# A graph network kernel on one core: table gathers over 128 partitions instead of 125

## The chip, the cores and the metric

One core of a Trainium2 chip runs the whole program in one launch. The metric is device time in microseconds. The profile is one execution, recorded by the hardware profiler.

## The reference

50,000 nodes with 96 features, 12,500 edges sorted by destination. Each of four layers normalizes the rows, applies relu, runs a graph convolution and adds the result to x:

```python
h = jnp.maximum(_layernorm(x), 0.0)
x = x + gcn_twice(h)            # h[src] * norm summed at dst, two rounds, with weights
x = x + sage_twice(h)           # mean over x[src] at dst, two rounds
x = x + gated_messages(h)       # MLP over (h[src], edge_attr) summed at dst, node MLP, layer norm
# fourth layer: 16 rounds
for _ in range(16):
    h_neighbors = segment_sum(norm * h[row], col)
    h = 0.9 * h_neighbors + 0.1 * x
x = x + h
```

(`h` is taken anew from x ahead of each layer.) All nodes need the node-wise work. Only nodes with an incoming edge need sums over edges.

## The kernel before, in words

**Tiling.** The program works on tiles of P = 125 rows, one row per partition: 12,500 edges are T = 100 tiles, KT = 20 tiles are a block, CH = 4 tiles a chunk, so there are DC = 25 chunks. EQ holds one 125x125 matrix per tile, which sums the edges of a destination on TensorE.

**A round.** A round fetches the 100 tiles of source rows from a table in DRAM, sums them, and writes the next table. The gather (L609, on GpSimd's queue) is one indirect DMA per tile: 125 indices in column t of sidx pick 125 rows of 96 floats (384 B), which land in M, a ring of SLOTS = 20 tiles of 128 floats per partition. The wait on s_seg ahead of each chunk keeps a gather from overwriting a slot that TensorE still reads. TensorE multiplies EQ by M into PSUM (`seg_tile`, L952), DVE adds the result to HD (`arrive`, L1823 and L1825), and SyncE (SP) writes HD to the table in six groups (`table_rows`, by way of `wide`, L396 and L397). GpSimd waits for all six groups of a table (s_tb) before the next round's first gather. A gather raises its semaphore by 16, and TensorE waits for a whole chunk (`landed`), in the last chunk for each tile.

**The stages.** First come loads, 201 gathers of input rows (L583 and L588), a map of nodes (L593 and L598) and the source rows' own layers. Five rounds follow with other work between; four of them gather from a table (`gather(tab[k], k)`). Then a loop of two turns with 8 rounds each runs the 16 rounds of the last layer. Beside those rounds run the node-wise layers for all 50,000 nodes, in 10 pairs of blocks: ScalarE loads x (LX) and stores the output, TensorE, ScalarE and DVE compute. The order on each engine is written out by hand: `steps` on TensorE and DVE calls `sums` at fixed places, which issues so many tiles of the round's work. At the end GpSimd scatters the finished rows (L630).

**What the change touches.** M and its view R (the first 1920 floats of each of 125 partitions, a buffer of zeros and later an output buffer), sidx (int32, 125 x 100, written once on DVE from the map, 20 columns at a time), the gather in `gather`, and the memsets at the start of DVE's program (L1326 to L1328).

Of the kernel before, what the change touches and what calls it, by code (L numbers as in the profile page):

```python
# [5 lines left out]
I32 = mybir.dt.int32  # L6
# [2 lines left out]
AX = mybir.AxisListType.X  # L9

P = 125
F = 96
FE = 32
NN = 50000
NE = 12500
T = NE // P
KT = 20
CH = 4
NC = KT // CH
EB = T // KT  # L20
NB = NN // P // KT
SLOTS = 20
LO = 112
T1 = T + 1
SROW = P * T1
STEPS = 16
# [5 lines left out]
WN = ["W1", "W2", "WR1", "WL1", "WR2", "WL2", "MW1", "MW2", "GW1", "UA", "UB", "UW2"]  # L32
WC = {n: i * F for i, n in enumerate(WN)}
GW2 = len(WN) * F
BC = {n: GW2 + 1 + i for i, n in enumerate(["b1", "s1", "mb", "gb", "ub"])}
# [5 lines left out]
def gnn_kernel(nc, x, edges, ew, dst_rows, attr, wts, lnp, ident_in, place, out):  # L41
    ctx = ExitStack()
    with ctx:
        def sb(name, shape, dt=F32):
            return ctx.enter_context(nc.sbuf_tensor(name, shape, dt))

        def sem(name):
            return ctx.enter_context(nc.semaphore(name))
# [4 lines left out]
        V, A, PE = nc.vector, nc.scalar, nc.tensor  # L53

        EQ = sb("EQ", [P, T, P])
        XD = sb("XD", [P, T1, F])
        HD = sb("HD", [P, T1, F])
        M = sb("M", [P, SLOTS, F + FE])
        LX = [sb(f"LX{i}", [P, KT, F]) for i in range(2)]
        LH = [sb(f"LH{i}", [P, KT, F]) for i in range(2)]  # L60

        R = M[:].rearrange("p s f -> p (s f)")[:, 0:KT * F].rearrange("p (k f) -> p k f", k=KT)
        HT = sb("HT", [F + 1, 3, CH * P])
        UT = sb("UT", [F + 1, 3, CH * P])
        TE = sb("TE", [128, 2, CH * P])
# [18 lines left out]
        mrow = sb("mrow", [P, T1, 2])  # L84
        mg = mrow[:, 0:T, :]
        slotf = sb("slotf", [P, T])
        sidx = sb("sidx", [P, T], I32)
        didx = sb("didx", [P, T1], I32)
        HB = sb("HB", [T, 2, F])
        AB = sb("AB", [T, 2, T])  # L90
# [49 lines left out]
        s_slot = sem("s_slot")  # L140
# [132 lines left out]

        S_OUT = [LX[1], R]

# [27 lines left out]
        def tiles(c):  # L303

            return range(c * CH, c * CH + CH) if c < DC else range(T, T1)
# [9 lines left out]
        def group_of(c):  # L315

            return min(c // NC, 4) if c < DC - 1 else NG - 1
# [15 lines left out]
        def unit(rnd, c):  # L333

            return rnd * UN + c
# [58 lines left out]
        def wide(q, dst, src, done):  # L394

            q.dma_start(dst[0:LO], src[0:LO]).then_inc(done, 16)  # L396
            q.dma_start(dst[LO:P], src[LO:P]).then_inc(done, 16)  # L397
# [23 lines left out]
        def _(sp):  # L421
# [31 lines left out]
            for k in range(2):  # L453
                wide(sp, nm[:, k * 400:(k + 1) * 400], R.rearrange("p k f -> p (k f)")[:, 0:400], s_mapz)

# [26 lines left out]
            def first_messages(c):  # L482
                k = c % NC * CH
                if c >= NC:
                    sp.wait_ge(s_seg, unit(0, c - NC) + 1)
                wide(sp, M[:, k:k + CH, 0:F], tabS[0][:, c * CH:(c + 1) * CH, :], s_m0[c % NC])

            def attributes(c):
                k = c % NC * CH
                if c >= NC:  # L490
                    sp.wait_ge(s_seg, unit(4, c - NC) + 1)
                wide(sp, M[:, k:k + CH, F:F + FE], attr[:, c * CH:(c + 1) * CH, :], s_attr[c % NC])

# [50 lines left out]
            for s in range(n_slots("l2")):  # L544
                seg_c, _, _, b_c, *_ = slot_at("l2", s)
                if seg_c in ENDS[:5]:
                    layer_rows("l2", seg_c)
                if seg_c is not None and seg_c + NC < DC:
                    attributes(seg_c + NC)
                for b in range(1, NG):  # L550
                    if b_c == ENDS[b]:
                        residual(b - 1)
                        start_rows(b - 1)
# [24 lines left out]
        @block.gpsimd  # L578
        def _(gp):
            gp.wait_ge(s_const, 16 * 15)  # L580

            for t in range(T):
                gp.indirect_dma_start(HD[:, t, :], None, x,  # L583
                                      bass.IndirectOffsetOnAxis(ei[:, 0, t:t + 1], 0)).then_inc(s_xs[t // KT], 16)
            gp.wait_ge(s_eq, T // SB)
            for t in range(T1):
                rows = ei[:, 1, t:t + 1] if t < T else bidx[:]
                gp.indirect_dma_start(XD[:, t, :], None, x, bass.IndirectOffsetOnAxis(rows, 0))\  # L588
                    .then_inc(s_xd[group_of(t // CH)], 16)
            gp.wait_ge(s_deg, 1)  # L590
            gp.wait_ge(s_mapz, 64)
            for t in range(T1):
                gp.indirect_dma_start(nmap, bass.IndirectOffsetOnAxis(didx[:, t:t + 1], 0),  # L593
                                      mrow[:, t, :], None, bounds_check=NN - 1, oob_is_err=False)\
                    .then_inc(s_maps, 16)
            gp.wait_ge(s_maps, 16 * T1)
            for t in range(T):
                gp.indirect_dma_start(mg[:, t, :], None, nmap,  # L598
                                      bass.IndirectOffsetOnAxis(ei[:, 0, t:t + 1], 0)).then_inc(s_mapg[t // KT], 16)

            def gather(table, rnd, turn=None):

                for c in range(DC):
                    n = unit(rnd, c - NC if c >= NC else c - NC - 1) + 1
                    gp.wait_ge(s_seg, n if turn is None else turn.at(s_seg, GROUP * UN, n))
                    gp.sem_inc(s_turn, 1)
                    for t in tiles(c):
                        done = s_g[c % NC] if c < DC - 1 else s_gl[t % CH]
                        gp.indirect_dma_start(M[:, t % SLOTS, 0:F], None, table,  # L609
                                              bass.IndirectOffsetOnAxis(sidx[:, t:t + 1], 0)).then_inc(done, 16)  # L610

            gp.wait_ge(s_slot, EB)
            for k in range(1, 5):
                for b in range(NG):
                    gp.wait_ge(s_tb[b], 32 * k)
                gather(tab[k], k)

            with gp.Fori(0, STEPS // GROUP) as r:
                turn = Turn(gp, r)
                for i in range(GROUP):  # L620
                    for b in range(NG):
                        gp.wait_ge(s_tb[b], turn.at(s_tb[0], GROUP * 32, 32 * (5 + i)))
                    gp.sem_inc(s_turn, 1)
                    gather(tab[5 + i % 2], 5 + i, turn)
            for lane in range(2):
                gp.wait_ge(s_hl[lane], 32 * (NB // 2 + 1))
            for b in range(NG):
                gp.wait_ge(s_res, b + 1)
                for t in range(*GROUPS[b]):
                    gp.indirect_dma_start(out, bass.IndirectOffsetOnAxis(didx[:, t:t + 1], 0),  # L630
                                          HD[:, t, :], None, bounds_check=NN - 1, oob_is_err=False)\
                        .then_inc(s_out, 16)
            gp.wait_ge(s_out, 16 * T1)
# [17 lines left out]
        def _(act):  # L651
# [194 lines left out]
            def scale(g, ch):  # L846
# [7 lines left out]
                for t in tiles(ch):  # L854
                    last = A.activation(M[:, t % SLOTS, 0:F], M[:, t % SLOTS, 0:F], ACT.Copy, scale=wgt[:, t:t + 1])
                last.then_inc(s_sc, 1)
# [64 lines left out]
        def _(pe):  # L921
# [17 lines left out]
            def edge_tile(rnd, k):  # L939

                return PE.matmul(PS[unit(rnd, DC) % 2][0:T, 0:F], LAST[:, k, :], M[:, (T - CH + k) % SLOTS, 0:F],
                                 start=(k == 0), stop=(k == CH - 1))
# [271 lines left out]
        def _(dve):  # L1214
# [109 lines left out]
                return v.unsqueeze(2).broadcast_to([P, n, F])  # L1324

            V.memset(HT[F:F + 1, :, :], 1.0)  # L1326
            V.memset(R, 0.0).then_inc(s_zero, 1)
            V.memset(UT[F:F + 1, :, :], 1.0).then_inc(s_init, 1)  # L1328
            dve.wait_ge(s_const, 16 * 15)
# [65 lines left out]
            for b in range(T // SB):  # L1395
                dve.wait_ge(s_bc[b], 32)
                for k in range(SB):
                    t = b * SB + k
# [260 lines left out]
            def place_rows(b):  # L1659


                at = slice(b * KT, b * KT + KT)
                has, own, at1 = ef[:, 3, at], ef[:, 2, at], slot1[:, at]
                dve.wait_ge(s_mapg[b], 16 * KT)
                V.tensor_scalar(has, mg[:, at, 0], 1.0, None, ALU.min)
                V.tensor_scalar(own, at1, -1.0, -float(SROW), ALU.mult, ALU.add)
                dve.drain()
                V.tensor_tensor(own, own, has, ALU.mult)
                V.tensor_tensor(wgt[:, at], mg[:, at, 1], has, ALU.subtract)
                dve.drain()  # L1670
                V.tensor_tensor(own, own, mg[:, at, 0], ALU.add)
                V.scalar_tensor_tensor(out=wgt[:, at], in0=wgt[:, at], scalar=1.0, in1=wcol[:, at], op0=ALU.add,
                                       op1=ALU.mult)
                dve.drain()
                V.tensor_tensor(own, own, at1, ALU.add)
                V.tensor_tensor(wgt[:, at], wgt[:, at], outw[:, at], ALU.mult)
                dve.drain()
                V.tensor_scalar(own, own, float(SROW - 1), None, ALU.add)
                dve.drain()
                V.tensor_copy(sidx[:, at], own).then_inc(s_slot, 1)  # L1680

            LN_D = S_STAT
            assert c.stat == LN_D
# [241 lines left out]
```

## Time and profile before

| | us |
|---|---|
| median of 3 runs | 4427.55 (4415.44 to 4439.21) |
| profiled execution, time | 4419.23 |
| profiled execution, span | 4417.1 |
| GpSimd (POOL) busy | 3135.2 (71%) |
| VectorE (DVE) busy | 2646.8 (60%) |
| TensorE (PE) busy | 2519.8 (57%) |
| ScalarE (ACT) busy | 1704.0 (39%) |

The span is the time from the first to the last recorded event. A line such as L609 is a line of the kernel. In the groups, the part after the bar is busy time and mean, then the engine's idle time just before these instructions and what ended it; "issue" means that nothing in the profile explains the pause.

### The profile page before, as it was taken

Reading aid. Unit: us, or ns where it says so; the run is one execution under the profiler, and the core shown is the slowest. Engines: PE = TensorE matmul, PEld = TensorE weight load, DVE = VectorE, ACT = ScalarE, POOL = GpSimd, SP = SyncE. Lnnn points to the kernel's source line nnn. Section 1 sums busy time; section 2 is a strip of 40 time slices with the busy share of each in tenths; the row PEclk is TensorE's granted clock in tenths of the full one; section 3 lists DMA queues with packets and bytes.
Section 4 is the critical chain, followed back from the end, with each engine's and each line's share of the span. In section 5 each row is a group of like instructions: output and inputs, shape, how many; then the busy total and the mean of one; then the engine's idle time right before and its main releaser. Section 6 shows DMA issues by size and latency. Waiting matters only on the chain.

```text
span 4417.1 us, 55971 instructions
## 1 busy us (share of the span) xinstructions
PE 2519.8 (57%) x13786; PEld 2153.6 (49%) x13786; DVE 2646.8 (60%) x9664; ACT 1704.0 (39%) x4065; POOL 3135.2 (71%) x2507
## 2 busy tenths in 40 slices
PE   5786366577787456373755747467374754737410
PEld 4564245456765345363644636356364654636400
DVE  5686743443425567676775757647676675766720
ACT  1466763422456543332433333233343424334300
POOL 7777766586664077877877876877877877876867
PEclk9686576697797767575766657557585766757555
DMA  5342342221212132323223232322322323232231
GB/s 112 87 126 44 71 107 52 61 60 45 72 35 57 45 74 56 102 57 90 69 56 91 68 91 55 96 63 56 93 66 72 87 55 91 60 91 64 75 80 27
DMA packets 223137, 316.06 MB, mean 72 GB/s; under 512 B 160496, under 2 KB 175404, under 8 KB 222317
## 3 DMA queue, kind: packets, MB, share of 16 engines
q0 software_dynamic: 153760, 112.63, 12.8%
q1 hardware_dynamic: 62897, 161.40, 12.4%
q10 hardware_dynamic: 6160, 38.40, 3.2%
q8 instruction: 123, 2.02, 0.2%
q14 instruction: 197, 1.61, 0.1%
HBM read 144.10 MB, written 164.81 MB: 70 GB/s over the span
## 4 chain that ended last, share of the span: by engine, by line
POOL 33%; issue 13%; PE 7%; DMA 7%; DVE 2%; ACTq 1%; ACT 1%; POOLq 0%; DVEq 0%; SPq 0%
POOL M L609 30%; DMA M<-tab,sidx 4%; PE PS L952 3%; POOL out L630 2%; PE PA L1037 2%; DMA LX<-in_x 2%; PE PB L971 2%; PE PT L962 1%; DMA tab<-HD 1%; DVE bst L1279 1%; ACT LH L657 0%; ACTq L396 0%; DVE LH L1579 0%; ACTq L397 0%; DMA HB<-HD 0%
## 5 line engine op out<-in xcount | busy, mean ns | idle before, releaser
L609 POOL DMA_INDIRECT M<-tab,sidx x2000 | 2498.6, 1249 | 1082.0 <-issue 991.6
L952 PE MATMUL PS<-M,EQ 125*125 125x96 f32 x4200 | 917.0, 356 | 1243.3 <-DMA M<-tab,sidx 1150.2
L952 PEld LDWEIGHTS PS<-M,EQ 125*125 125x125 f32 x4200 | 827.6, 268 | 1362.0 <-issue 1134.3
L657 ACT ACTIVATE LH<-LX,lnv 125x96 f32<-125x96 f32 x1200 | 447.8, 455 | 767.3 <-DVE lnv L1265 767.3
L971 PE MATMUL PB<-W,UT 97*125 97x96 f32 x3202 | 521.2, 317 | 89.0 <-DVE UT L1300 48.0
L971 PEld LDWEIGHTS PB<-W,UT 97*125 97x125 f32 x3202 | 496.0, 232 | 140.8 <-issue 119.8
L1823 DVE TENSOR_TENSOR HD<-PS,HD 125x384 f32<-125x384 f32 x400 | 221.8, 554 | 414.9 <-PE PS L952 412.5
L1279 DVE BATCH_NORM_STATS2 bst<-LX 125x6 f32<-125x96 f32 x1620 | 349.4, 251 | 128.7 <-DMA LX<-in_x 116.4
L1037 PE MATMUL PA<-HT,W 96*96 96x250 f32 x1200 | 413.6, 454 | 0.0
L962 PE MATMUL PT<-ident,LH 125*96 125x125 f32 x1480 | 298.3, 339 | 173.7 <-ACT LH L678 97.3
L808 ACT ACTIVATE UT<-PA,W 96x500 f32<-96x500 f32 x352 | 235.8, 670 | 413.4 <-PE PA L1037 309.2
L962 PEld LDWEIGHTS PT<-ident,LH 125*96 125x96 f32 x1480 | 224.5, 169 | 186.3 <-ACT LH L678 100.6
L776 ACT ACTIVATE HT<-PT 96x500 f32<-96x500 f32 x300 | 173.2, 577 | 344.5 <-PE PT L962 344.1
L1815 DVE TENSOR_TENSOR HD<-HD,XD 125x384 f32<-125x384 f32 (+1 forms) x416 | 228.2, 549 | 31.7 <-issue 0.9
L1813 DVE TENSOR_TENSOR HD<-HD,asc 125x384 f32<-125x384 f32 (+1 forms) x416 | 224.0, 538 | 0.9 <-issue 0.7
L1037 PEld LDWEIGHTS PA<-HT,W 96*96 96x96 f32 x1200 | 202.9, 204 | 22.3
L800 ACT ACTIVATE TE<-PA,W 96x500 f32<-96x500 f32 x151 | 101.2, 670 | 256.2 <-PE PA L1037 131.2
L630 POOL DMA_INDIRECT out<-HD,didx x101 | 137.5, 1362 | 54.2 <-issue 54.2
L657 ACT ACTIVATE LH<-LH,lnv 125x96 f32<-125x96 f32 x400 | 145.3, 453 | 48.0 <-DVE lnv L1265 48.0
L839 ACT ACTIVATE HT<-PT 96x500 f32<-96x500 f32 x208 | 110.8, 563 | 133.4 <-PE PT L962 133.4
L583 POOL DMA_INDIRECT HD<-in_x,ei x100 | 122.2, 1222 | 42.2 <-issue 30.2
L598 POOL DMA_INDIRECT mrow<-nmap,ei x100 | 129.3, 1293 | 31.7 <-issue 30.2
(211 smaller groups left out, 4084.2 us busy)
## 6 DMA issues: line engine op xcount, KB each, us to landing
tab<-HD SPq DMA_DIRECT2D x84, 840.0 KB
M<-tab,sidx POOLq DMA_INDIRECT x2000, 3.2
LX<-in_x ACTq DMA_DIRECT2D x20, 840.0 KB
out<-LH ACTq DMA_DIRECT2D x20, 840.0 KB
tab<-LX SPq DMA_DIRECT2D x17, 840.0 KB
tab<-HD SPq DMA_DIRECT2D x21, 672.0 KB
tab<-LH SPq DMA_DIRECT2D x14, 840.0 KB
tab<-HD SPq DMA_DIRECT2D x84, 97.5 KB
```

Of the source, the lines that this page charges most:

```text
L609: gp.indirect_dma_start(M[:, t % SLOTS, 0:F], None, table, bass.IndirectOffsetOnAxis(sidx[:, t:t + 1], 0)).then_inc(done, 16)
L630: gp.indirect_dma_start(out, bass.IndirectOffsetOnAxis(didx[:, t:t + 1], 0), HD[:, t, :], None, bounds_check=NN - 1, oob_is_err=False)\
L657: last = A.activation(H[:, k, :], X[:, k, :], func, bias=lnv[:, slot, 1, k:k + 1], scale=lnv[:, slot, 0, k:k + 1])
L808: A.activation(UT[0:F, n % 3, 0:cols], src, func, bias=bias(bname)).then_inc(s_aev, 1)
L952: last = PE.matmul(PS[unit(rnd, ch) % 2][0:P, k * F:(k + 1) * F], EQ[:, t, :], M[:, t % SLOTS, 0:F], start=True, stop=True)
L962: last = PE.transpose(PT[n % 2][0:width, k * P:(k + 1) * P], rows(k), ident[:])
L971: last = PE.matmul(PB[n % 2][0:P, k * cols:(k + 1) * cols], l(k), rh, start=(j == 0), stop=(j == len(parts) - 1))
L1037: last = PE.matmul(PA[na % 2][0:F, c0:c1], w(["W1", "WR1", "UA"][step]), HT[0:F, n % 3, c0:c1], start=True, stop=True)
L1279: last = V.bn_stats(bst[:, lane, i * CH + k, :], X[:, i * CH + k, :])
L1813: V.tensor_tensor(HD[:, at, :], HD[:, at, :], sized(asc[:, at], n_tiles(ch)), ALU.mult)
L1815: V.tensor_tensor(HD[:, at, :], HD[:, at, :], XD[:, at, :], ALU.add).then_inc(s_self, 1)
L1823: V.tensor_tensor(HD[:, span(ch), :], ps(n), HD[:, span(ch), :], ALU.add).then_inc(s_left, 1)
```

## The change

Two tensors get 128 partitions instead of 125: M becomes the lower 125 partitions of a new tensor MG, and sidx is allocated with 128. The gather reads 128 indices and writes 128 partitions of MG. The indices of the three extra partitions are set to 0 once, so each gather fetches row 0 of its table three times into partitions 125 to 127, which nothing reads. The input gathers, the map and the final scatter stay at 125.

```diff
+PG = 128
...
-        M = sb("M", [P, SLOTS, F + FE])
+        MG = sb("MG", [PG, SLOTS, F + FE])
+        M = MG[0:P]
...
-        R = M[:].rearrange("p s f -> p (s f)")[:, 0:KT * F].rearrange("p (k f) -> p k f", k=KT)
+        R = M.rearrange("p s f -> p (s f)")[:, 0:KT * F].rearrange("p (k f) -> p k f", k=KT)
...
-        sidx = sb("sidx", [P, T], I32)
+        sidx = sb("sidx", [PG, T], I32)
...
-                        gp.indirect_dma_start(M[:, t % SLOTS, 0:F], None, table,
+                        gp.indirect_dma_start(MG[:, t % SLOTS, 0:F], None, table,
                                               bass.IndirectOffsetOnAxis(sidx[:, t:t + 1], 0)).then_inc(done, 16)
...
             V.memset(HT[F:F + 1, :, :], 1.0)
+            V.memset(sidx[:], 0)
             V.memset(R, 0.0).then_inc(s_zero, 1)
...
-                V.tensor_copy(sidx[:, at], own).then_inc(s_slot, 1)
+                V.tensor_copy(sidx[0:P, at], own).then_inc(s_slot, 1)
```

## Rows read from the trace of the kernel before

**Rows 1.** The page: span, busy time per engine, busy tenths in 40 slices.

```profile
span 4417.1 us, 55971 instructions
...
PE 2519.8 (57%) x13786; PEld 2153.6 (49%) x13786; DVE 2646.8 (60%) x9664; ACT 1704.0 (39%) x4065; POOL 3135.2 (71%) x2507
...
DVE  5686743443425567676775757647676675766720
...
POOL 7777766586664077877877876877877877876867
```

**Rows 2.** The page: the chain that ended last, by line.

```profile
POOL M L609 30%; DMA M<-tab,sidx 4%; PE PS L952 3%; POOL out L630 2%; PE PA L1037 2%; DMA LX<-in_x 2%; PE PB L971 2%; PE PT L962 1%; DMA tab<-HD 1%; DVE bst L1279 1%; ACT LH L657 0%; ACTq L396 0%; DVE LH L1579 0%; ACTq L397 0%; DMA HB<-HD 0%
...
by line: POOL M L609 30.2%; issue 13.1%; DMA M<-tab,sidx 4.1%; PE PS L952 2.5%; POOL out L630 2.4%; PE PA L1037 2.0%; DMA LX<-in_x 2.0%; PE PB L971 1.6%; PE PT L962 1.0%; DMA tab<-HD 0.8%; DVE bst L1279 0.5%; ACT LH L657 0.5%; ACTq L396 0.4
```

**Rows 3.** Groups by line: busy, mean ns, idle before and its releasers.

```profile
L609 POOL DMA_INDIRECT M<-tab,sidx x2000 | 2498.6, 1249 | 1082.0 <-issue 991.6 <-PE PS L952 90.4
L952 PE MATMUL PS<-M,EQ 125*125 125x96 f32 x4200 | 917.0, 356 | 1243.3 <-DMA M<-tab,sidx 1150.2 <-ACT M L855 84.5 <-DVE HD L1823 8.2
```

**Rows 4.** Line 609 alone, 1733 to 4232 us; with group, busy, mean.

```profile
L609 POOL DMA_INDIRECT M<-tab,sidx x1498 | 1879.1, 1254 | 610.9 <-issue 599.3 <-PE PS L952 11.6
...
L609 POOL DMA_INDIRECT M<-tab,sidx x1498: 1208/1212/4370, 1732.0 to 4220.5; - x188
...
DMA to landing us min/median/max: 3.0/3.2/10.5
```

**Rows 5.** Timeline of POOL inside a round: start, us, instruction, idle before.

```profile
2570.42 1.21 POOL L609 DMA_INDIRECT M<-tab,sidx  x1 [0.30 <-issue]
2571.94 1.21 POOL L609 DMA_INDIRECT M<-tab,sidx  x1 [0.31 <-issue]
```

**Rows 6.** Timeline of all engines between two rounds.

```profile
2554.55 0.31 DVE L1825 SCALAR_TENSOR_TENSOR HD<-PS,asc,HD 100x96 f32<-100x96 f32 x1
2554.89 0.31 SPq L396 DMA_DIRECT2D tab<-HD  x1
...
2559.19 1.25 POOL L609 DMA_INDIRECT M<-tab,sidx  x1 [10.82 <-issue]
```

**Rows 7.** Busy time by stretch: rounds of the early stages, then of the loop.

```profile
873.00:1046.00 173.00, 128.22 (x720) 90.84 (x720) 67.39 (x179) 42.91 (x79) 121.24 (x100) 0.87 0.23 58
1223.00:1560.00 337.00, 227.40 (x1320) 165.58 (x1320) 168.04 (x622) 194.33 (x481) 120.66 (x96) 0.80 0.19 48
...
1901.00:2065.00 164.00, 102.18 (x524) 90.00 (x524) 124.60 (x434) 63.67 (x146) 125.68 (x100) 0.66 0.24 61
2902.00:3068.00 166.00, 118.36 (x630) 104.12 (x630) 108.63 (x384) 63.98 (x136) 122.72 (x100) 0.70 0.23 60
3568.00:3740.00 172.00, 79.96 (x440) 71.51 (x440) 114.55 (x408) 60.32 (x149) 128.94 (x104) 0.62 0.33 81
```

**Rows 8.** The DMA view, 2565 to 2571 us: busy tenths in 40 slices, queues.

```profile
DMA  2000000621100000005403100000153021000036
...
q0 software_dynamic: 250, 0.19, 14.3%
```

**Rows 9.** The DMA view, 2572.0 to 2573.5 us, about one gather: packets by size.

```profile
DMA packets 64, 0.05 MB, mean 33 GB/s; under 512 B 49, under 2 KB 54, under 8 KB 64
```

**Rows 10.** The page: GpSimd's DMA queue: packets, MB, share of 16 engines.

```profile
q0 software_dynamic: 153760, 112.63, 12.8%
```

**Rows 11.** Line 598, gathers of 8 B rows: duration min/median/max ns, landing.

```profile
L598 POOL DMA_INDIRECT mrow<-nmap,ei x100: 1208/1212/3197, 481.6 to 639.8; - x100
...
DMA to landing us min/median/max: 2.5/2.7/6.7
```

**Rows 12.** Groups by line on DVE, 0 to 20 us.

```profile
L1327 DVE MEMSET M<- 125x1920 f32 x1 | 1.7, 1658 | 0.4 <-issue 0.4
...
L1338 DVE CAST ef<-ei 125x400 f32<-125x400 int32 x1 | 0.4, 370 | 6.0 <-DMA pcol<-in_place 6.0
```

**Rows 13.** Timeline of POOL at the start.

```profile
12.49 1.38 POOL L583 DMA_INDIRECT HD<-in_x,ei  x1 [12.05 <-DMA pcol<-in_place]
```

## The prediction

> **What bounds the kernel now.** I read the page first. GpSimd (POOL) is the busiest engine, 3135.2 of 4417.1 us, and its line in the 40 slices stays at 7 to 8 through the loop, where no other engine does [rows 1]. The chain that ended last runs through the gather at L609 for 30% of the span, through "issue" (the pause ahead of a gather is booked there) for another 13%, and through the gathers' transfers for 4% [rows 2]. Then the groups by line: 2000 table gathers take 2498.6 us, 1249 ns each, with 1082.0 us idle ahead of them, and TensorE's segment matmuls (L952) idle 1243.3 us, nearly all for those gathers [rows 3]. So TensorE waits for GpSimd and not the other way round: GpSimd waits for TensorE 90.4 us in all [rows 3].
>
> Then single stretches. Between 1733 and 4232 us, 15 of the 16 rounds of the step loop, 1498 gathers are 1879.1 us busy and have 599.3 + 11.6 us idle before them, 2490 of 2499 us in all [rows 4]: GpSimd's own sequence fills the loop. A gather begins every 1.52 us, 1.21 busy and 0.30 pause [rows 5]. So 100 of them take some 152 us of a round of 164 to 172 us; the rest is one gap per round, plus instructions longer than the floor (1208 ns least, 1212 median, 1254 mean [rows 4]). In one such gap the last sums leave DVE, the table is written, and the next gather starts 10.8 us after the one before it ended [rows 6]. The four rounds ahead of the loop look alike: about 100 gathers and 121 us of POOL in 173 to 183 us, the fourth 121 us in 337 because a long stage follows it [rows 7].
>
> **How one gather travels.** In a stretch in which only the gathers' queue moved data, the transfers cover only some of the 16 DMA engines: each burst ends in slices at 1 to 3 tenths busy, that is 2 to 5 engines [rows 8]. A window with one gather holds 64 packets: 49 under 512 B, 5 more under 2 KB, and 10 more under 8 KB [rows 9]. A gather moves 125 x 384 B = 48,000 B. Ten packets of 11 rows (4224 B) and five of 3 rows (1152 B) make exactly that: I conclude, by arithmetic and not from a row that names engines, that five engines carry 25 rows each in three packets. The 49 small packets are completions (the increment is 16) and some 33 others with next to no data.
>
> **The change, part by part.**
>
> 1. *128 rows instead of 125.* Bytes rise by 2.4%, 1152 B a gather, 2.3 MB in all, against q0's 112.63 MB [rows 10]. If all 16 engines take 8 rows each, a gather is 16 packets of 3072 B and 16 completions, 32 packets instead of 64. The Trainium skill, "DMA: Bandwidth & Descriptors", section "Why a DMA increments its semaphore by 16 and not by 1", says that the number of engines is the largest one up to 16 that divides the slowest dimension. By that rule 125 gives 5 and 128 gives 16; the first agrees with the 10 + 5 packets read above.
>
> 2. *Landing.* A gather lands 3.2 us after its start (median, 3.0 at least, 10.5 at most) [rows 4]. The nearest row for a transfer that is no longer three packets deep on one engine is L598, 125 rows of 8 B, with 2.7 us [rows 11]. So the landing drops by 0 (no new split) to 0.5 us; I take 0.5, since 3072 B on each engine is nearer to little data than to 9600 B. It stands on the path once per round, where the last gather is awaited: 20 x 0.5 = 10 us. Where the table writes or input loads share the engines, three packets in turn with theirs become one; the transfers' 4% of the chain is 181 us [rows 2], and I allow 5 us for it. Together -15, bounds 0 and -40.
>
> 3. *The instruction itself.* This is the large term, and the trace holds only 125-row gathers. Above: growth with the rows, 1249 x 128/125 = 1279 ns, +0.03 us. Below: if its time went by the packets it prepares, 32/64 of 1.21, about -0.6 us. The row nearest in kind says that bytes do not matter: 8 B rows have the same 1208 and 1212 ns as 384 B rows [rows 4, 11]. So the time goes into preparing, some of it fixed, some by row and engine. With fewer packets for nearly the same rows I take a sixth of the lower bound's distance, -0.10 us (1.21 becomes about 1.11). It is the weakest number here. In the loop every gather is on the path: 1600 x 0.10 = 160 us. Of the 400 ahead of it I count three quarters, since the gaps and the stage after the fourth round stay: 30 us. Together -190.
>
>    Rule against row: the Trainium skill, same page, section "Anatomy of one DMA — SWDGE (gpsimd) path", calls descriptor generation small and variable, so that many descriptors can be emitted before the cost shows. By it term 3 is zero and the sum is -15 alone; that is the first rival.
>
> 4. *Clearing sidx on DVE.* One memset of 128 x 100 words; the one beside it (L1327, 1920 words a partition) takes 1658 ns [rows 12], so about 0.1 to 0.2 us. DVE then idles 6.0 us for the constants (L1338 [rows 12]), and GpSimd starts only at 12.49 us, after 12.05 us of waiting for them [rows 13]: cost 0, or 0.2 without that cover. The copy into sidx[0:P] and the views of M are the same instructions. No wait is added on any engine, and nothing is queued behind a new one.
>
> **What is late next.** At a gather every 1.42 us a round is 142 + about 14 = 156 us. DVE has at most 125 us of work in a loop round and TensorE 118 (of the 15 rounds the rows show the one with the most for each) [rows 7], so the next bound is not reached, though stalls on input loads become more visible.
>
> **The sum.** Against its own execution: 4419.2 (span 4417.1 [rows 1] plus 2.1 around it) - 190 - 15 = 4214. The median of the three runs is 4427.6, 8.3 above that execution, so 4222; rounded, 4225.
>
> **Rivals.**
>
> *Only the landing moves.* For it: the flat 1208 to 1212 ns at any row size [rows 4, 11]; against it: the halved packet count. 4427.6 - 15 = 4412, between 4388 and 4428. Chance 0.28.
>
> *The instruction shrinks much more*, by 0.25 us. Then 100 x 1.27 + 14 = 141 us a round, still over DVE's 125 [rows 7]: 1600 x 0.25 + 75 + 15 = 490, of which I drop some 100 for stalls on the other engines: about 4035. For it: 33 needless small packets per gather would go. Chance 0.12.
>
> *It does not do what it says*: the three rows ride along with the same few engines, or two are still deep enough that nothing is won. Speaks for it: no row shows how a 128-row gather splits. Time 4428 within 10. Chance 0.06.
>
> *Slower: three more rows lengthen the instruction.* Place: the same 2000 gathers, price up to +0.03 us each; 1600 x 0.03 + 9 = 57 us, and with the landing not gaining (all 16 engines must now be free of table writes and loads before the last row lands) 4485. It decides from +0.013 us an instruction, 22 us in all. Against it: bytes do not move the instruction. Chance 0.12.
>
> **How the numbers follow.** Forecast, instruction shorter by 0.04 to 0.18 us: 4085 to 4345 as its own range, chance 0.42. The predicted time is its centre, 4225. The range for all cases holds the forecast, most of the larger gain and nearly all of "only the landing": 4030 to 4440; outside are the slower case (0.12) and half of the large gain (0.06). About 0.5% (22 us) is what a measurement of this kernel can tell from no change. Faster by more than that: 0.42 + 0.12 + a third of 0.28 = 0.63. Within it: two thirds of 0.28 + 0.06 = 0.25. Slower: 0.12.
>
> **What would show it.** Right: in a window with one gather, 32 or so packets instead of 64, all of them under 8 KB at some 3 KB; q0's packets on the page at about 153,760 [rows 10] - 2000 x 32 = 90,000; L609's landing at 2.7 us; L609's median near 1110 ns with the pause still 0.30 and the start-to-start step at 1.42 us; rounds of 156 us. Wrong: L609 still at 1212 ns, then the rounds are within a microsecond of today's 164 to 172 and only the gap between them shrinks; or 1240 ns, then the kernel is slower. The prediction is furthest off if preparing a gather costs by packet or by row per engine, since then one term of 2000 multiplies an error of 0.1 us into 190 us.

## The result, and the profile after

The changed kernel takes 3997.13 us (median of 6 runs, 3989.73 to 4010.21), the kernel before 4420.3 us beside it. The ratio is 0.904, 95% interval 0.9019 to 0.9062: 9.6% faster, against a forecast of some 4.5%. The time lies below the stated range of 4030 to 4440 us. The profiled execution has a span of 3987.6 us, 429.5 less than before.

The page of the changed kernel: span, busy time, slices, and the chain by line, which answer to [rows 1, 2].

```profile
span 3987.6 us, 55972 instructions
...
PE 2356.6 (59%) x13786; PEld 2022.9 (51%) x13786; DVE 2614.1 (66%) x9665; ACT 1697.7 (43%) x4065; POOL 2624.9 (66%) x2507
...
DVE  5677754544534568869686878848778786967720
...
POOL 7877784756743217667667676766767765766767
...
q0 software_dynamic: 89760, 112.73, 12.5%
...
POOL MG L611 15%; PE PS L954 4%; PE PA L1039 3%; DMA LX<-in_x 3%; PE PB L973 3%; POOL out L632 3%; DMA MG<-tab,sidx 3%; PE PT L964 2%; DVE bst L1281 2%; ACT LH L659 1%; DVE LH L1582 1%; DVE TE L1299 1%; DVEq L1817 1%; DMA tab<-HD 1%; DVE LX L1477 1%
```

GpSimd loses 510.3 us of busy time, and its line in the loop falls to 5 to 7, where DVE's is now mostly the higher one. DVE and ScalarE hardly change. TensorE loses 163.2 us with the same 13,786 matmuls; what goes with it is the mean granted clock (1 is full speed), before and after:

```profile
core 0: 4417.1 us, clock 0.680
...
core 0: 3987.6 us, clock 0.711
```

The gather's share of the chain halves, from 30% to 15%, and no other line comes near it. The queue's packets fall from 153,760 [rows 10] to 89,760: 2000 x 32 fewer.

The groups by line of the changed kernel answer to [rows 3]; below them is line 611 alone over the whole run, which answers to [rows 4] (over its whole run the kernel before has the same medians as there, 1212 ns and 3.2 us).

```profile
L611 POOL DMA_INDIRECT MG<-tab,sidx x2000 | 1987.4, 994 | 1165.6 <-issue 939.9 <-PE PS L954 153.4 <-DMA tab<-HD 72.4
...
L611 POOL DMA_INDIRECT MG<-tab,sidx x2000: 939/946/4378, 686.5 to 3791.7; - x182
...
DMA to landing us min/median/max: 2.4/2.5/5.5
```

A gather's instruction fell from 1212 to 946 ns (median) and its landing from 3.2 to 2.5 us. The timeline of GpSimd inside a round, as [rows 5]:

```profile
2363.14 0.94 POOL L611 DMA_INDIRECT MG<-tab,sidx  x1 [0.30 <-issue]
2364.39 0.94 POOL L611 DMA_INDIRECT MG<-tab,sidx  x1 [0.30 <-issue]
```

The step is 1.25 us, was 1.52; the pause stays at 0.30. And the DMA view over one gather, 2363.1 to 2364.4 us, as [rows 8, 9]:

```profile
DMA  0000000000000994299430400000000000000000
...
DMA packets 32, 0.05 MB, mean 38 GB/s; under 512 B 16, under 2 KB 16, under 8 KB 32
...
q0 software_dynamic: 32, 0.05, 15.8%
```

32 packets instead of 64: 16 small completions and 16 of over 2 KB. The burst begins at nine tenths of the 16 engines, where the old one reached six at most and thinned out to one to three. This is the split of 16 x 8 rows; by the rule of the Trainium skill ("DMA: Bandwidth & Descriptors", section "Why a DMA increments its semaphore by 16 and not by 1") it should be so, and the trace agrees.

**Where the 429 us came from.** The loop's first gather starts at 1559.9 us before and at 1474.8 after, 85 us earlier. From there on, the 1600 gathers of the loop in groups by line, first of the kernel before (1560 to 4240 us):

```profile
L609 POOL DMA_INDIRECT M<-tab,sidx x1600 | 2007.8, 1255 | 768.0 <-issue 755.2 <-PE PS L952 12.8
```

and of the changed kernel (1475 to 3811 us):

```profile
L611 POOL DMA_INDIRECT MG<-tab,sidx x1600 | 1601.4, 1001 | 830.9 <-issue 782.7 <-PE PS L954 48.1
```

Busy time falls by 406.4 us, idle time grows by 62.9: 343.5 net, and 85 + 344 = 429. (Both idle sums hold 114 us ahead of the loop's first gather, which cancel.) The 62.9 are what comes late next. Some 29 us of it lie inside the rounds, with GpSimd's waits for TensorE (12.8 us became 48.1); the other 33 us lie between rounds, where GpSimd's 15 pauses grew from 171 to 204 us in all. Rounds take 140 to 153 us now, and DVE works up to 124 of 141 (as [rows 7]):

```profile
2055.00:2208.00 153.00, 79.25 (x438) 71.38 (x439) 109.06 (x401) 59.90 (x149) 101.50 (x101) 0.61 0.33 90
2208.00:2349.00 141.00, 91.30 (x556) 81.00 (x555) 123.67 (x435) 56.58 (x124) 102.08 (x101) 0.76 0.26 71
```

### The profile page after: what moved, and what is told of

The parts are those of the page before. It is cut to its first block, busy times and chain, and to the rows that moved or that the text cites. A ratio compares the mean times of both kernels' runs of the same rounds, so it can differ in the third digit from the quotient of the medians.

```text
span 3987.6 us, 55972 instructions
## 1 busy us (share of the span) xinstructions
PE 2356.6 (59%) x13786; PEld 2022.9 (51%) x13786; DVE 2614.1 (66%) x9665; ACT 1697.7 (43%) x4065; POOL 2624.9 (66%) x2507
## 3 DMA queue, kind: packets, MB, share of 16 engines
q0 software_dynamic: 89760, 112.73, 12.5%
## 4 chain that ended last, share of the span: by engine, by line
POOL 18%; PE 12%; issue 12%; DVE 9%; DMA 7%; ACT 2%; DVEq 2%; ACTq 1%; POOLq 0%; SPq 0%
POOL MG L611 15%; PE PS L954 4%; PE PA L1039 3%; DMA LX<-in_x 3%; PE PB L973 3%; POOL out L632 3%; DMA MG<-tab,sidx 3%; PE PT L964 2%; DVE bst L1281 2%; ACT LH L659 1%; DVE LH L1582 1%; DVE TE L1299 1%; DVEq L1817 1%; DMA tab<-HD 1%; DVE LX L1477 1%
## 5 line engine op out<-in xcount | busy, mean ns | idle before, releaser
L611 POOL DMA_INDIRECT MG<-tab,sidx x2000 | 1987.4, 994 | 1165.6 <-issue 939.9
L954 PE MATMUL PS<-MG,EQ 125*125 125x96 f32 x4200 | 853.2, 339 | 882.7 <-DMA MG<-tab,sidx 762.0
L954 PEld LDWEIGHTS PS<-MG,EQ 125*125 125x125 f32 x4200 | 777.1, 253 | 966.1 <-issue 751.0
L973 PE MATMUL PB<-W,UT 97*125 97x96 f32 x3202 | 486.2, 302 | 152.3 <-DVE UT L1302 110.8
L973 PEld LDWEIGHTS PB<-W,UT 97*125 97x125 f32 x3202 | 453.4, 215 | 210.6 <-issue 190.3
L964 PE MATMUL PT<-ident,LH 125*96 125x125 f32 x1480 | 282.9, 326 | 234.9 <-ACT LH L659 119.1
L1039 PE MATMUL PA<-HT,W 96*96 96x250 f32 x1200 | 372.0, 415 | 0.0
L964 PEld LDWEIGHTS PT<-ident,LH 125*96 125x96 f32 x1480 | 209.6, 161 | 250.8 <-ACT LH L659 119.2
L1039 PEld LDWEIGHTS PA<-HT,W 96*96 96x96 f32 x1200 | 182.8, 185 | 18.2
L632 POOL DMA_INDIRECT out<-HD,didx x101 | 137.7, 1363 | 53.7 <-issue 53.7
L973 PEld LDWEIGHTS PB<-ident,UT 96*125 96x125 f32 x804 | 113.5, 212 | 73.1 <-issue 36.3
```

The lines of the kernel that those rows point to most:

```text
L611: gp.indirect_dma_start(MG[:, t % SLOTS, 0:F], None, table, bass.IndirectOffsetOnAxis(sidx[:, t:t + 1], 0)).then_inc(done, 16)
L954: last = PE.matmul(PS[unit(rnd, ch) % 2][0:P, k * F:(k + 1) * F], EQ[:, t, :], M[:, t % SLOTS, 0:F], start=True, stop=True)
L964: last = PE.transpose(PT[n % 2][0:width, k * P:(k + 1) * P], rows(k), ident[:])
L973: last = PE.matmul(PB[n % 2][0:P, k * cols:(k + 1) * cols], l(k), rh, start=(j == 0), stop=(j == len(parts) - 1))
L1039: last = PE.matmul(PA[na % 2][0:F, c0:c1], w(["W1", "WR1", "UA"][step]), HT[0:F, n % 3, c0:c1], start=True, stop=True)
```

## The experiments

### What sets the instruction's time: seven row counts in one kernel

```diff
                     for t in tiles(c):
...
-                        gp.indirect_dma_start(MG[:, t % SLOTS, 0:F], None, table,
-                                              bass.IndirectOffsetOnAxis(sidx[:, t:t + 1], 0)).then_inc(done, 16)
+                        if t in (50, 51):
+                            gp.indirect_dma_start(MG[0:127, t % SLOTS, 0:F], None, table,
+                                                  bass.IndirectOffsetOnAxis(sidx[0:127, t:t + 1], 0)).then_inc(done, 16)
+                        elif t % 6 == 0:
+                            gp.indirect_dma_start(MG[0:112, t % SLOTS, 0:F], None, table,
+                                                  bass.IndirectOffsetOnAxis(sidx[0:112, t:t + 1], 0)).then_inc(done, 16)
...
```

> From the changed kernel, the number of rows in a table gather goes by tile: 112, 120, 124, 125, 126 or 128 by t mod 6, and 127 for tiles 50 and 51; each number has its own line. Rows past the number fetched keep what the slot held before, so the sums of the 112, 120 and 124 row tiles leave edges out. Theory A (a gather is split over the largest number of engines up to 16 that divides its rows, and GpSimd's time goes by the rows per engine): two points are known, 25 rows per engine 1212 ns and 8 rows 946 ns, a line of 15.6 ns per row with 0.82 us fixed. It gives 112 (7 on 16 engines) 930 ns, 120 (8 on 15) 946, 124 (31 on 4) 1306, 125 (25 on 5) 1212, 126 (9 on 14) 962, 127 (127 on 1) 2.8 us, 128 946 ns. Theory B (128 is a special case, a full set of partitions or a power of two): all but 128 stay at 1212 ns within 30. Theory C (time goes by all rows): 112 is fastest, 128 slowest. Total by A: close to 4100 us.

Measured: 4253.24 us in one run of a kernel that leaves out some edges. The gathers by line (duration min/median/max in ns) for 127, 112, 120, 124, 125, 126 and 128 rows in turn:

```profile
L612 POOL DMA_INDIRECT MG<-tab,sidx x40: 2550/2562/2952, 773.9 to 3986.4; - x40
...
L615 POOL DMA_INDIRECT MG<-tab,sidx x340: 937/949/2840, 705.5 to 4050.7; - x170
...
L618 POOL DMA_INDIRECT MG<-tab,sidx x340: 982/991/2549, 706.8 to 4052.0; - x170
...
L621 POOL DMA_INDIRECT MG<-tab,sidx x320: 1292/1303/2898, 708.0 to 4053.3; - x160
...
L624 POOL DMA_INDIRECT MG<-tab,sidx x320: 1206/1212/1674, 709.6 to 4054.9; - x160
...
L627 POOL DMA_INDIRECT MG<-tab,sidx x320: 992/999/2667, 711.2 to 4048.2; - x160
...
L630 POOL DMA_INDIRECT MG<-tab,sidx x320: 953/960/3932, 712.5 to 4049.5; - x160
```

One row more or less makes all the difference, in no order of size: 127 rows take 2562 ns, 128 take 960. Sorted by rows per engine, under the largest divisor up to 16, they fall in line: 8 on 15 engines 991, 9 on 14 999, 25 on 5 1212, 31 on 4 1303, 127 on one 2562. From 9 to 127 that is 13.2 ns a row (1563 / 118). On all 16 engines, 7 rows took 949 and 8 took 960. Theory B (128 is special) falls with 112, 120 and 126 rows; theory C (all rows count) falls with 127 against 128. Theory A holds in order, but its sizes do not all: 112, 120, 126 and 128 rows came 14 to 45 ns above its values and 127 rows 0.24 us below, and its total missed by 150 us. The split over 15 engines cost 31 ns more than the same 8 rows on all 16.

### 126 rows in every gather

```diff
-                        gp.indirect_dma_start(MG[:, t % SLOTS, 0:F], None, table,
-                                              bass.IndirectOffsetOnAxis(sidx[:, t:t + 1], 0)).then_inc(done, 16)
+                        gp.indirect_dma_start(MG[0:126, t % SLOTS, 0:F], None, table,
+                                              bass.IndirectOffsetOnAxis(sidx[0:126, t:t + 1], 0)).then_inc(done, 16)
```

> The changed kernel with 126 rows in each table gather instead of 128, nothing left out. Theory A: 9 rows on each of 14 engines, instruction 962 ns, landing 2.5 to 2.6 us, total about 3997 + 1600 x 0.016 + 5 = 4025 us. Theory B: instruction 1212 ns and the kernel at 4420 us.

Measured: 4073.91 us (4066.58 to 4077.2), ratio 0.9207 (0.9168 to 0.9246). The instruction and the landing, from the line's own view:

```profile
L611 POOL DMA_INDIRECT MG<-tab,sidx x2000: 992/996/4915, 699.8 to 3874.5; - x182
...
DMA to landing us min/median/max: 2.5/2.6/8.1
```

In a window of five gathers the packets show the split itself:

```profile
DMA packets 158, 0.25 MB, mean 42 GB/s; under 512 B 87, under 2 KB 87, under 8 KB 157
```

70 packets are over 2 KB: 14 in each gather, for 14 engines with 9 rows. Theory B is out for the whole kernel too. 50 ns more per instruction cost 77 us. The expectation was 49 us too low, mostly since the instruction takes 996 and not 962 ns.

### The gather alone put back

```diff
-                        gp.indirect_dma_start(MG[:, t % SLOTS, 0:F], None, table,
-                                              bass.IndirectOffsetOnAxis(sidx[:, t:t + 1], 0)).then_inc(done, 16)
+                        gp.indirect_dma_start(MG[0:125, t % SLOTS, 0:F], None, table,
+                                              bass.IndirectOffsetOnAxis(sidx[0:125, t:t + 1], 0)).then_inc(done, 16)
```

> The changed kernel with the gather alone put back to 125 rows; the larger tensors and the added memset stay. Both theories: 4420 us within 0.3%, instruction 1212 ns, landing 3.2 us, because the memset lies in a wait for constants. If the layout or the memset had a part in the gain, it would be below 4400 us.

Measured: 4423.89 us, ratio 1.0007 (0.9986 to 1.0028). The instruction is back at 1209 ns and the landing at 3.2 us. The larger tensors and the memset cost and bring nothing that this interval (9 us to either side) can tell; the gain comes with the three extra rows.

### GpSimd's step or the landing

Both fell with the change. These four kernels add work on GpSimd behind each gather, so that its step grows while the landing does not.

```diff
+        pad = sb("pad", [128, 64])
...
                                               bass.IndirectOffsetOnAxis(sidx[:, t:t + 1], 0)).then_inc(done, 16)
+                        gp.memset(pad[:], 0.0)
+                        gp.drain()
```

> The changed kernel with a small memset on GpSimd (128 partitions x 64 floats) and a drain behind each table gather, so that GpSimd's own time per gather rises while the landing stays at 2.5 us. If the gain is GpSimd's time per gather, each 0.1 us that the pair adds to the step between gathers (1.25 us in the changed kernel) costs 140 to 170 us, and a step of 1.52 us brings back 4390 to 4420 us. Rival, the gain is mainly the faster landing: at a step of 1.52 us it stays below 4200 us.

Measured: 8083.09 us, ratio 1.8273 (1.8191 to 1.8355). The edit was far too strong to tell the theories apart:

```profile
4007.61 0.95 POOL L612 DMA_INDIRECT MG<-tab,sidx  x1 [2.79 <-issue]
4008.56 0.17 POOL L614 MEMSET pad<- 128x64 f32 x1
4011.06 0.95 POOL L612 DMA_INDIRECT MG<-tab,sidx  x1 [2.33 <-issue]
```

The memset takes 0.17 us, but with the drain the pause ahead of the next gather grows from 0.30 to over 2 us. How the drain does that, no run here shows. Without it, and with a ring of buffers instead:

```diff
+        pad = sb("pad", [128, 8, 60])
...
                     gp.sem_inc(s_turn, 1)
+                    u = (rnd - 1) * T + c * CH - CH
+                    if u > 0:
+                        gp.wait_ge(s_pad, u if turn is None else turn.at(s_pad, GROUP * T, u))
+                        gp.sem_inc(s_turn, 1)
...
                                               bass.IndirectOffsetOnAxis(sidx[:, t:t + 1], 0)).then_inc(done, 16)
+                        gp.memset(pad[:, ((rnd - 1) * T + t) % 8, :], 0.0).then_inc(s_pad, 1)
```

> The changed kernel with one memset on GpSimd (128 partitions x 60 floats) behind each table gather, into a ring of eight buffers, with no drain. It lengthens GpSimd's step by the memset's 0.17 us (its duration in the run with the drain), to about 1.42 us; the landing stays at 2.5 us. If the gain is GpSimd's time per gather: 2000 x 0.17 x 0.8 (0.8 is what the 126 row kernel showed: 4074 - 3997 = 77 us for 2000 x 0.048) = 270 us more, 4240 to 4330 us. Rival, the gain is mainly the faster landing: below 4100 us.

Measured: 4023.08 us, ratio 0.9082 (0.9067 to 0.9096). The expected step of 1.42 us was wrong, so the totals say little either way; the timeline shows why:

```profile
2362.07 0.16 POOL L619 MEMSET pad<- 128x60 f32 x1
2362.40 1.08 POOL L617 DMA_INDIRECT MG<-tab,sidx  x1 [0.16 <-issue]
2363.48 0.16 POOL L619 MEMSET pad<- 128x60 f32 x1
```

The memset begins as the gather ends, and only 0.16 us of pause are left behind it. So it ran almost wholly inside the old pause of 0.30. Over the loop the median step is 1.28 us. Then three memsets:

```diff
-                        gp.memset(pad[:, ((rnd - 1) * T + t) % 8, :], 0.0).then_inc(s_pad, 1)
+                        for j in range(3):
+                            op = gp.memset(pad[:, ((rnd - 1) * T + t) % 8, j, :], 0.0)
+                        op.then_inc(s_pad, 1)
```

> The changed kernel with three memsets on GpSimd (128 partitions x 18 floats each) behind each table gather. One memset of 0.17 us lengthened the step from 1.25 to 1.28 us only, since it ran in the pause of 0.30 us between two gathers; 0.16 us of pause stayed. Three should take 0.4 us and leave that 0.16: step 0.95 + 0.4 + 0.16 = 1.51 us, as before the change, while the landing stays at 2.5 us. If the gain is GpSimd's time per gather: 2000 x 0.26 x 0.8 = 416 us more, 4370 to 4420 us. Rival, the gain is mainly the faster landing: below 4200 us.

Measured: 4120.45 us, ratio 0.9306 (0.9276 to 0.9335). Three overlap to 0.22 us together and the step is 1.33, again short of what was expected. Nine of them, of 6 floats each instead of 18, reach the goal:

```diff
-                        for j in range(3):
+                        for j in range(9):
```

> The changed kernel with nine memsets on GpSimd (128 partitions x 6 floats each) behind each table gather. One and three gave steps of 1.28 and 1.33 us, 0.03 us for each further one, so nine give 1.50 us, the step of the kernel before within 0.02, with the landing at 2.5 us instead of 3.2. From three memsets (4120 us) at 0.75 us of total per us of step and gather: 4120 + 2000 x 0.17 x 0.75 = 4375 us, and the difference to the kernel before at the same step (4424 less some 25 for 1.50 instead of 1.52) is what the landing is worth: 20 to 30 us. Rival, the landing carries more than 100 of the 420 us: below 4300 us at that step.

Measured: 4356.84 us, ratio 0.9856 (0.9809 to 0.9903).

```profile
2363.59 0.95 POOL L617 DMA_INDIRECT MG<-tab,sidx  x1 [0.15 <-issue]
2364.55 0.39 POOL L620 MEMSET pad<- 128x6 f32 x9
2365.08 0.95 POOL L617 DMA_INDIRECT MG<-tab,sidx  x1 [0.15 <-issue]
...
DMA to landing us min/median/max: 2.4/2.5/5.1
```

A step of 1.49 us with the new landing gives 4357 us. From three memsets to nine the total rose by 236 us for 2000 x 0.162 us of step, 0.73. By that slope the old step of 1.517 us with the new landing would be 4357 + 2000 x 0.023 x 0.73 = 4391 us. (From none to one memset the slope was 0.5 and from one to three 0.87; they give 4380 and 4397.) So the step carries 4391 - 3997 = 394 of the 423 us, and the landing with all the rest about 30, an estimate; the interval of this run alone is 20 us to either side. The rival with over 100 us in the landing is out. The granted clock is back at 0.680 in this run, the old value, although the gathers kept their 128 rows: the higher clock of the changed kernel came with its shorter step and is part of what the step carries.

### Still fewer rows per engine

```diff
+                        gp.indirect_dma_start(MG[0:16, t % SLOTS, 0:F], None, table,
+                                              bass.IndirectOffsetOnAxis(sidx[0:16, t:t + 1], 0)).then_inc(done, 16)
```

> The changed kernel with only 16 rows in each table gather; the sums leave out the edges of the other partitions, which stay as the slots held them. One row on each of 16 engines. Theory A: 946 - 7 x 13.4 ns (the slope between 31 and 127 rows per engine in the mixed run) = 0.85 us. Theory of a fixed instruction time below 8 rows per engine: 0.94 us. The step falls by 0.09 us, 190 us in 2000 gathers. If GpSimd's time is still all on the path: 3840 us; if TensorE and DVE now set the pace of the rounds: 3900 us or more.

Measured: 3875.36 us, ratio 0.8746 (0.873 to 0.8762), for a kernel that leaves out the edges of the other partitions.

```profile
L611 POOL DMA_INDIRECT MG<-tab,sidx x2000: 841/847/4351, 707.1 to 3690.0; - x182
...
DVE 19%; PE 13%; issue 10%; POOL 8%; DMA 5%; DVEq 3%; ACT 3%; ACTq 1%; SPq 0%; POOLq 0%
...
POOL MG L611 6%; DVE bst L1281 4%; PE PS L954 4%; PE PA L1039 3%; PE PB L973 3%; POOL out L632 3%; PE PT L964 2%; ACT LH L659 2%; DMA LX<-in_x 2%; DVEq L1817 2%; DVE LH L1582 2%; DMA MG<-tab,sidx 2%; DVE HD L1816 1%; DVE HD L1826 1%; DVE TE L1299 1%
```

847 ns was expected to a few ns: about 0.83 us are fixed, and 8 rows per engine cost 14 ns each ((946 - 847) / 7). The total lies between the two cases named: 99 ns of 2000 gathers brought 122 us, 0.62 of them, less than the 0.73 to 0.8 seen at longer steps, though the landing fell too (2.2 us) and an eighth of the rows moved. The gather is down to 6% of the chain and DVE has become its largest part.

### 128 rows in the other indirect transfers

```diff
-        XD = sb("XD", [P, T1, F])
-        HD = sb("HD", [P, T1, F])
+        XDG = sb("XDG", [PG, T1, F])
+        HDG = sb("HDG", [PG, T1, F])
+        XD, HD = XDG[0:P], HDG[0:P]
...
             V.memset(sidx[:], 0)
+            V.memset(didx[:], NN)
+            V.memset(mrowG[:], 0.0)
+            V.memset(HDG[:, T, :], 0.0)
...
                     gp.indirect_dma_start(out, bass.IndirectOffsetOnAxis(didx[:, t:t + 1], 0),
-                                          HD[:, t, :], None, bounds_check=NN - 1, oob_is_err=False)\
+                                          HDG[:, t, :], None, bounds_check=NN - 1, oob_is_err=False)\
```

> The changed kernel with 128 rows in all other indirect transfers too, except the one for the last tile's input rows: the input gathers, the map's scatter and gather, and the final scatter (its extra indices lie outside the tables and are skipped). Nothing is left out. Each of these 502 instructions should fall by 0.27 us. The 101 of the final scatter are on the path alone: 27 us. Of the 401 ahead of the first table gather (107 us) much is hidden, since GpSimd waits 47 us there for the first table: 0 to 60 us. Total 3910 to 3970 us, ratio to the kernel before 0.885 to 0.899. Rival, scatters do not split like gathers: 3990 us.

Measured: 3966.78 us (3959.61 to 3971.39), ratio 0.8956 (0.894 to 0.8971), clear of the changed kernel's 0.904.

```profile
L634 POOL DMA_INDIRECT out<-HDG,didx x101 | 115.7, 1145 | 50.2 <-issue 30.5 <-DVE HDG L1865 19.7
L602 POOL DMA_INDIRECT mrow<-nmap,ei x100 | 108.0, 1080 | 31.6 <-issue 30.2 <-DMA nmap<-mrow,didx 1.4
L597 POOL DMA_INDIRECT nmap<-mrow,didx x101 | 98.9, 979 | 30.8 <-issue 30.8
L587 POOL DMA_INDIRECT HDG<-in_x,ei x100 | 95.4, 954 | 40.8 <-issue 30.2 <-DMA pcol<-in_place 10.6
```

Scatters gain as gathers do: in the changed kernel the final scatter still took 137.7 us (1363 ns each on average), now 115.7. Of the two profiled executions this one is 22.9 us shorter. Its loop begins 14 us earlier (1460.8 against 1474.8 us; 1469.5 in the next kernel, with the same transfers), so the earlier transfers gave some 5 to 14 us; from the last table gather's start to the end it is 18 us shorter, for the final scatter; and its loop took 9 us longer, for which no run gives a reason.

These transfers also settle a rival that the mixed kernel leaves open, that the time goes by the packets and not by the rows per engine. The kernel before held the first half of the answer, in a window of one period of L598 (600 to 601.52 us), the gather of 8 B rows, and this kernel holds the second:

```profile
q0 software_dynamic: 32, 0.00, 8.5%
...
L602 POOL DMA_INDIRECT mrow<-nmap,ei x100: 940/944/2912, 394.4 to 531.6; - x100
```

With 125 rows that gather sent 32 packets, no more than a 128-row table gather, and yet took 1212 ns [rows 11]. With 128 rows it takes 944. So halving the packets is not what shortened the instruction.

### Moving the pause in the hand-written order

```diff
-        STEP_V, PAUSE_V = PAIR_V * PAIRS_G // GROUP, 6
+        STEP_V, PAUSE_V = PAIR_V * PAIRS_G // GROUP, 10
```

> The kernel with 128 rows in all indirect transfers, and in the hand-written order PAUSE_V is 10 instead of 6: in each round the places with no sums on TensorE and DVE are 10 units of work long instead of 6, as the gap between two rounds (14 us of 146) has grown against the round since it was 11 us of 167. If the waits inside a round come from sums placed too late or too early for the faster gathers, it wins 10 to 30 us against the 3967 us without it; if TensorE and DVE are simply fuller, no change within 10 us, or a loss, as the sums are squeezed into fewer places.

Measured, on top of the kernel with 128 rows everywhere: 3937.54 us, ratio 0.8889 (0.8864 to 0.8915), 29 us less. GpSimd's wait for TensorE in the loop, from the line's own view, first without and then with it:

```profile
  PE PS L956: 51.9, 58
```

```profile
  PE PS L956: 31.4, 63
```

So part of the given-back time was not a full engine: it lay in the order of work. That this order had been right for the old gather is likely, as GpSimd waited only 12.8 us for TensorE in the loop then, but no run has the old gather with another pause. A pause of 14:

```diff
-        STEP_V, PAUSE_V = PAIR_V * PAIRS_G // GROUP, 10
+        STEP_V, PAUSE_V = PAIR_V * PAIRS_G // GROUP, 14
```

> The kernel with 128 rows everywhere and PAUSE_V 14. 6 gave 3967 and 10 gave 3937 us. If the gap between rounds is what the pause has to match (14 us of 146, some 12 of the 125 units of a round), 14 is near the best or just past it: 3925 to 3945 us.

Measured: 3940.6 us, ratio 0.8907 (0.8866 to 0.8947), the same as with 10 within the intervals. The kernel with 128 rows everywhere and a pause of 10 beats both kernels, by 11.1% and 1.5%.

## Why the prediction was right or wrong

**The bound** was right. GpSimd's own sequence filled the loop: what bears that reading is not that busy and idle time add up to the window, as they always do, but that only 11.6 us of the idle time were waits for another engine [rows 4]. By the estimate above, 394 of the 532 us that 2000 gathers save (0.266 us each) came out in the total.

**Part 1, the split**, was right: 32 packets, all full ones alike at 3072 B, and q0 at 89,760 against the 90,000 forecast. The working that read five engines out of ten packets and five packets is borne out by the mixed kernel, where 124, 125, 126 and 127 rows line up by it, and by the 14 packets of a 126-row gather.

**Part 2, the landing**, was right in kind and small in size: 0.7 us less, not 0.5, and with all the rest some 30 us instead of 15, within the bounds of 0 to 40.

**Part 3, the instruction, is the step that failed.** It is the term that was mis-sized: "-0.10 us" was -0.266, and its 190 us were about 394. That bytes do not set the time was right, as 127 against 128 rows shows; that the time goes into preparing fits, but no trace looks inside the instruction. But a sixth of the distance to a bound is no working, and the bound itself, time by packets, was one that the trace of the kernel before could rule out (L598, 32 packets at 1212 ns). The same trace had the better lever: five engines with 25 rows each before, 16 with 8 after, so that a term by rows per engine loses two thirds, and not three rows in 125 or half the packets. How large such a term is no row of the kernel before could show; the runs give 13 to 14 ns a row and some 30 ns for a split below 16. By the rule that calls descriptor generation small and variable (Trainium skill, same page, section "Anatomy of one DMA — SWDGE (gpsimd) path") the time would have been 4412; the trace does not agree for these gathers, whose instruction took 266 of 1212 ns less with 17 rows fewer on each engine, 2000 times over.

**The full weight of the loop** was wrong the other way. Every gather's saving was to count in full there; the loop gave back 62.9 of 406.4 us inside and between its rounds. "The next bound is not reached" was too confident at 1.25 us a step, where DVE reaches 124 of 141 us in a round and another order of the sums wins 29 us.

**Part 4, the memset**, was right: the kernel with it and 125 rows is at ratio 1.0007.

**The rivals.** The one with a much shorter instruction (-0.25 us, 4035 us, 0.12) came nearest. It deserved more than the forecast, and the 100 us that it took off for stalls were about right: with 0.266 us its sum is 425 + 80 + 15 = 520 us before stalls, and 423 came out. "Only the landing" falls with the nine memsets, "slower" with the instruction's 946 ns, "it does not do what it says" with the 32 packets. The range ended at 4030, 33 us above the result: it was drawn around a guessed third term instead of holding the whole of its bounds. Two of its smaller figures do not come out as stated: the centre of 4085 to 4345 is 4215 and not 4225, and 22 us slower is reached from +0.012 us an instruction. Neither changes the outcome.

## What to carry to other kernels

Where GpSimd paces the kernel, give every indirect transfer on its queue a row count that splits over all 16 engines, even if some rows are fetched for nothing: what it cost GpSimd here went by rows per engine, so 128 rows were cheaper than 125 and far cheaper than 127. Look at the packets of one transfer by size before costing it; here they showed how many engines carry it. After a large gain on the pacing engine, try a hand-written order anew: here that was worth another 29 us.

## What had not been expected of the hardware

- 127 rows took 2562 ns of GpSimd and 128 took 960 in the same kernel.
- A 125-row gather sent some 33 packets with next to no data besides its 15 full ones and 16 completions; a 128-row gather sends none of them. The counts fit one rule: each of the 16 engines sends as many packets as the fullest one, empty or not, and a completion. That gives 16 x (3 + 1) = 64 for 125 rows and 16 x (1 + 1) = 32 for 126 and 128. For the mixed kernel it gives 4 packets an engine for 124 rows and 13 for 127, and with the 25,760 packets of the other transfers exactly the 117,280 that its queue sent.
- One short memset on GpSimd behind a gather (0.16 us) lengthened its step by only 0.03 us, nine by 0.24, as part of them falls into the 0.30 us that pass between two gathers anyway. A drain in that place made the pause over 2 us.
